# Attention heads of the routed rows only: one-hot products in place of the full head mix, and a new order beside the scan

## What was changed

The rank of each token among the 16 of its image now also makes two one-hot matrices on VectorE. `pick` selects, from the heads of each image, the four routed tokens while the product turns them to features: 128 slots (32 images of 4 ranks) in place of 512 rows. Wo is applied to the 128 slots. The result is split into a high and a low fp32r part, and `place` spreads the slots back to the four tiles of rows. The order of all three engines' lists beside the scan changes too. The constants grow by 185 columns.

```diff
+            def rank_products():
+                pe.wait_ge(ld_cst, 16)
+                pe.wait_ge(rank_ready, 1)
+                nc.tensor.matmul(rank_of_row, rank_spread.rearrange("b q c t -> b (q c t)"), group_of_batch,
+                                 start=False, stop=True, skip_group_check=True)
+                nc.tensor.matmul(rank_of_slot, of_batch, rank[:, :],
+                                 start=False, stop=True, skip_group_check=True).then_inc(rank_done, 1)
-            def heads_to_features(n):
+            def pick_heads(n):
                 pe.wait_ge(o_rows_ready, n + 1)
+                pe.wait_ge(pick_ready, 1)
                 for i in range(4):
-                    ins = tr(bank[6 + n][:, i * P:(i + 1) * P], head_rows[:, n, i * P:(i + 1) * P])
-                ins.then_inc(o_done, 1)
+                    ins = nc.tensor.matmul(bank[6 + n][:, i * 32:(i + 1) * 32], head_rows[:, n, i * P:(i + 1) * P],
+                                           pick[:, 4 * n + i].rearrange("p e r -> p (e r)"), start=True, stop=True)
+                ins.then_inc(picked_done, 1)
+            def mix_picked():
+                pe.wait_ge(ld_wo, 16)
+                pe.wait_ge(picked_act, 1)
+                pe.wait_ge(picked_dve, 1)
+                for c in range(C):
+                    ins = nc.tensor.matmul(mixed_slots, picked[:, c], wo_in[:, c], start=(c == 0), stop=(c == C - 1),
+                                           skip_group_check=True)
+                ins.then_inc(mixed_done, 1)
+            def place_mixed(t, last=True):
+                pe.wait_ge(place_ready, 1)
+                slots = place[:, TPT * t:TPT * (t + 1)].rearrange("p t b -> p (t b)")
+                pe.wait_ge(mixed_hi, 1)
+                nc.tensor.matmul(mix_dst(t), slots, y_hi, start=False, stop=False, skip_group_check=True)
+                pe.wait_ge(mixed_lo, 1)
+                ins = nc.tensor.matmul(mix_dst(t), slots, y_lo, start=False, stop=last, skip_group_check=True)
+                if last:
+                    ins.then_inc(y_done, 1)
-            def mix_heads(t, last=True):
-                ...
-                for c in range(C):
-                    for k in range(TPT):
-                        ins = nc.tensor.matmul(mix_dst(t)[B * k:B * k + B], oT[:, :, c, TPT * t + k], wo_in[:, c], start=False,
-                                               stop=(last and c == C - 1), skip_group_check=True)
...
             scores(0)
-            ternary_transposes()
             scan_step(7)
             scores(1)
             scan_step(8)
+            ternary_transposes()
+            rank_products()
             mix_states(1)
+            probs_to_keys(0)
+            mix_skip(1)
+            probs_to_keys(1)
+            attend(0)
             scan_step(9)
-            mix_skip(1)
-            probs_to_keys(0)
+            attend(1)
+            pick_heads(0)
             scan_step(10)
-            probs_to_keys(1)
+            pick_heads(1)
             scan_step(11)
-            attend(0)
+            mix_picked()
             scan_step(12)
-            attend(1)
-            heads_to_features(0)
             mix_states(2)
-            heads_to_features(1)
+            place_mixed(0)
+            place_mixed(1)
             scan_step(13)
-            mix_heads(0)
-            mix_heads(1)
-            mix_heads(2)
+            place_mixed(2)
+            place_mixed(3, last=False)
             scan_step(14)
-            mix_heads(3, last=False)
             scan_step(15)
...
             tanh_step(7)
+            tanh_step(8)
+            exp_half(0)
             copy_after(tern_T, 1, ternT_hi[:].rearrange("p k n -> p (k n)"), bank[3][:, :], ternT_hi_s)
-            exp_half(0)
-            tanh_step(8)
...
             exp_half(1)
+            copy_after(pT_done, 1, pT[:, 0:512], bank[6][:, :], pT_ready)
+            copy_after(pT_done, 2, pT[:, 512:1024], bank[7][:, :], pT_ready)
+            mask_by_row()
             tanh_step(9)
-            mask_by_row()
-            copy_after(pT_done, 1, pT[:, 0:512], bank[6][:, :], pT_ready)
+            copy_after(picked_done, 1, picked_part(0), picked_heads(0), picked_act)
+            down_weights_hi(0)
             tanh_step(10)
-            copy_after(pT_done, 2, pT[:, 512:1024], bank[7][:, :], pT_ready)
+            gated_rows(0)
+            gated_rows(1)
             tanh_step(11)
-            down_weights_hi(0)
-            gated_rows(0)
+            copy_after(mixed_done, 1, y_hi, mixed_slots, mixed_hi)
             tanh_step(12)
-            gated_rows(1)
             down_weights_hi(2)
-            heads(0)
-            act.wait_ge(ld_cst, 16)
-            nc.scalar.copy(had[:].rearrange("p k n -> p (k n)"), hadamard).then_inc(had_ready, 1)
+            nc.scalar.activation(table[:, :], neg_half[:, 0:1], ACT.Gelu)
             tanh_step(13)
-            nc.scalar.activation(table[:, :], neg_half[:, 0:1], ACT.Gelu)
             down_weights_hi(4)
             gated_rows(2)
+            tanh_step(14)
             gated_rows(3)
-            tanh_step(14)
...
             norm2(0)
-            for j in range(FJ):
+            gelu(0, 0)
+            nc.scalar.copy(had[:].rearrange("p k n -> p (k n)"), hadamard).then_inc(had_ready, 1)
+            for j in range(1, FJ):
                 gelu(0, j)
...
+            def pick_matrix():
+                ...
+                n_is = step(nc.vector.tensor_tensor(is_rank[:], rank_of_row.unsqueeze(2).to_broadcast([P, groups, TOPK]),
+                                                    ranks.unsqueeze(1).to_broadcast([P, groups, TOPK]), ALU.is_equal))
+                after(n_is)
+                nc.vector.tensor_tensor(pick, is_rank[:].unsqueeze(2).to_broadcast([P, groups, pairs, TOPK]),
+                                        pair_of_row.unsqueeze(1).unsqueeze(3).to_broadcast([P, groups, pairs, TOPK]),
+                                        ALU.mult).then_inc(pick_ready, 1)
+            def place_matrix():
+                nc.vector.scalar_tensor_tensor(place, rank_of_slot.unsqueeze(2).to_broadcast([P, T, B]), slot_rank,
+                                               slot_of_batch.unsqueeze(1).to_broadcast([P, T, B]),
+                                               ALU.is_equal, ALU.mult).then_inc(place_ready, 1)
+            def picked_features(n):
+                dve.wait_ge(picked_done, n + 1)
+                nc.vector.tensor_copy(picked_part(n), picked_heads(n)).then_inc(picked_dve, 1)
+            def split_mixed():
+                dve.wait_ge(mixed_hi, 1)
+                lo_part(y_lo, mixed_slots, y_hi).then_inc(mixed_lo, 1)
...
             n = step(nc.vector.tensor_tensor(eq[:], other, own, ALU.is_equal))
-            turn(6)
             after(n)
...
             nc.vector.tensor_scalar(m_bt[:, :], rank[:, :], TOPK - 0.5, None, ALU.is_lt).then_inc(ranked, 1)
+            nc.vector.tensor_tensor(rank_spread[:], rank[:, :].unsqueeze(1).unsqueeze(2).to_broadcast([B, NT, C, T]),
+                                    place_of_batch.unsqueeze(2).unsqueeze(3).to_broadcast([B, NT, C, T]),
+                                    ALU.mult).then_inc(rank_ready, 1)
+            turn(6)
             turn(7)
             shift(0, shift_max(0))
             turn(8)
             shift(1, shift_max(1))
+            n_sum0 = sums(0)
+            pick_matrix()
+            n_sum1 = sums(1)
+            scale_heads(0, n_sum0)
             turn(9)
-            n_sum0 = sums(0)
+            scale_heads(1, n_sum1)
             turn(10)
-            n_sum1 = sums(1)
-
+            picked_features(1)
+            place_matrix()
             turn(11)
             ...  (c_rows from the mask, then the low part of the ternary weights)
-            scale_heads(0, n_sum0)
+            split_mixed()
             turn(12)
-            scale_heads(1, n_sum1)
-            heads(1)
-            turn(13)
...
             add_mixed(0)
+            turn(13)
+            norm2(0)
             turn(14)
-            norm2(0)
             turn(15)
```

More of the change, by code:

```diff
@@ L51, in shape_constants @@
     spread = (np.arange(P)[:, None] % T == np.arange(P)[None, :] % T).astype(np.float32)
+    slot = np.arange(R // NT)
+    slot_batch, slot_rank = slot // TOPK, slot % TOPK
+    batch = np.arange(P)
+    of_batch = (batch[:, None] == slot_batch[None, :]) & (batch[:, None] < B)
+    group_of_batch = (batch[:, None] // NT == np.arange(B // NT)[None, :]) & (batch[:, None] < B)
+    place_of_batch = batch[:, None] % NT == np.arange(NT)[None, :]
+    row = np.arange(P)
+    pair = (row % (C * T) // T)[:, None] == (np.arange(C * NT) // NT)[None, :]
+    pair = pair & ((row // (C * T))[:, None] == (np.arange(C * NT) % NT)[None, :])
+    routing = np.concatenate([of_batch, group_of_batch, place_of_batch, slot_batch[:, None] == np.arange(B)[None, :],
+                              slot_rank[:, None], np.repeat(np.arange(TOPK)[None, :], P, 0), pair], axis=1)
```

(85 more changed lines are left out.)

## What the kernel has to compute

```python
scores = (x @ Wg)[..., 0] + bg[0]
_, idx = jax.lax.top_k(scores, 4)                  # 4 of 16 tokens of each image
mask = zeros((B, T), bool).at[arange(B)[:, None], idx].set(True)
xn = layernorm(x)
attn_out = (att @ vv).transpose(0, 2, 1, 3).reshape(B, T, D) @ Wo
h = tanh(h @ A.T + xt @ Wb); y = h @ Wc + Dp * xt  # scan, 16 steps; y stacked: ssm_out
x2 = x + (attn_out + ssm_out) * m + x * skip_gate * (1 - m)
out = x2 + gelu(layernorm(x2) @ W1 + b1) @ W2 + b2
# then: layernorm(h + out), Hadamard turn, 4-bit rows, ternary weights, layernorm
```

## Baseline

| | |
|---|---|
| median of 3 runs | 98.36 us (96.97 to 99.14) |
| profiled execution: its time, its span | 97.61 us, 95.8 us |
| TensorE busy (products / weight loads) | 84.3 us (88%) / 72.5 us (76%) |
| VectorE busy | 65.7 us (69%) |
| ScalarE busy | 48.8 us (51%) |
| GpSimd busy | 49.2 us (51%) |
| chain that ended last, by engine | TensorE 65%, VectorE 11%, GpSimd 9%, ScalarE 4% |
| TensorE busy, 40 to 44 and 44 to 48 us | 4.00 and 4.00 us |
| TensorE busy, 48 to 52 and 52 to 56 us | 3.75 and 3.88 us |

### One profiled run, no edit

The page is one execution under the profiler, slowest core; times in us unless marked ns, Lnnn a source line. Parts: engine busy times, 40 slices in busy tenths (PEclk is TensorE's granted clock), DMA queues, the critical chain, the costliest instruction groups (busy, mean ns, idle before and its releaser), DMA issues.

```text
span 95.8 us, 2998 instructions
## 1 busy us (share of the span) xinstructions
PE 84.3 (88%) x1209; PEld 72.5 (76%) x1209; DVE 65.7 (69%) x173; ACT 48.8 (51%) x119; POOL 49.2 (51%) x70
## 2 busy tenths in 40 slices
PE   3997999999998997999989999999999999994300
PEld 2366999998876776979879699979999999872200
DVE  4858786749866849888636799699447665668520
ACT  0446670051345584478759447990737934255400
POOL 7702256542505999992992496988203351014410
PEclk9999999999999999999999999999999999999965
DMA  1999899999970532100000000000000000100121
GB/s 16 383 386 343 164 329 216 248 304 282 261 272 10 142 86 58 42 24 0 7 0 7 0 3 7 0 0 0 0 0 7 0 0 4 54 0 0 27 87 50
DMA packets 9581, 9.15 MB, mean 95 GB/s; under 512 B 3552, under 2 KB 8544, under 8 KB 9568
## 3 DMA queue, kind: packets, MB, share of 16 engines
q1 hardware_dynamic: 8704, 8.05, 29.4%
q10 hardware_dynamic: 816, 0.79, 2.4%
q0 software_dynamic: 48, 0.13, 0.5%
HBM read 7.65 MB, written 0.52 MB: 85 GB/s over the span
## 4 chain that ended last, share of the span: by engine, by line
PE 65%; DVE 11%; POOL 9%; issue 5%; ACT 4%; POOLq 1%; DVEq 0%
PE bank L375 32%; PE bank L367 11%; PE bank L430 5%; POOL ternary_space L1441 4%; PE bank L468 4%; PE bank L480 4%; PE bank L494 3%; PE bank L590 2%; ACT early_r L821 2%; DVE early L1228 2%; POOL fw_in L1496 2%; PE bank L617 1%; POOL early_r L1459 1%; DVE x L1212 1%; PE bank L511 1%
## 5 line engine op out<-in xcount | busy, mean ns | idle before, releaser
L375 PE MATMUL bank<-early_r 128*128 128x256 f32 x88 | 12.3, 288 | 1.3 <-ACT early_r L981 0.8
L375 PEld LDWEIGHTS bank<-early_r 128*128 128x128 f32 x88 | 11.1, 190 | 2.0 <-ACT early_r L981 1.2
L375 PE MATMUL bank<-late_r,w_hi 128*128 128x256 f32 x64 | 11.6, 286 | 0.0
L948 ACT ACTIVATE ff_space<-bank,b1c 128x256 f32<-128x256 f32 x16 | 8.0, 500 | 6.7 <-PE bank L375 6.7
L844 ACT ACTIVATE early<-turned_rows 128x64 f32<-128x64 f32 x16 | 4.1, 255 | 10.7 <-DVE turned_rows L1065 10.6
L375 PEld LDWEIGHTS bank<-late_r,w_hi 128*128 128x128 f32 x64 | 9.3, 189 | 0.1
L367 PE MATMUL bank<-cst,early 128*128 128x128 f32 x44 | 7.9, 295 | 1.1 <-DVE early L1303 1.0
L1419 POOL TENSOR_TENSOR rstd<-var,neg_half 128x1 f32<-128x1 f32 (+1 forms) x7 | 4.7, 672 | 7.7 <-DVE var L1079 4.0
L375 PE MATMUL bank<-w_hi,early_r 128*128 128x256 f32 x40 | 8.3, 286 | 0.0
L1027 DVE TENSOR_TENSOR early_r<-bank,early_r 128x512 fp32r<-128x512 f32 x10 | 6.6, 686 | 2.2 <-ACT early_r L821 2.0
L367 PEld LDWEIGHTS bank<-cst,early 128*128 128x128 f32 x44 | 5.3, 148 | 3.4 <-issue 1.5
(11 more groups left out here) (165 smaller groups left out, 222.0 us busy)
## 6 DMA issues: line engine op xcount, KB each, us to landing
ff_space<-in_L_attn_W_dram SPq DMA_DIRECT2D x2, 1024.0 KB, 8.4
early<-in_x_dram SPq DMA_DIRECT2D x3, 512.0 KB, 6.2
early<-in_L_tok_W_dram ACTq DMA_DIRECT2D x3, 256.0 KB, 3.5
x<-in_L_tok_pos_emb_dram SPq DMA_DIRECT2D x4, 128.0 KB, 7.0
out_dram<-early SPq DMA_DIRECT2D x4, 128.0 KB
cst<-in_consts_dram SPq DMA_DIRECT2D x1, 456.0 KB, 7.3
blocks<-k_rows SPq DMA_DIRECT2D x3, 128.0 KB, 3.7
a_in<-in_L_attn_A_dram SPq DMA_DIRECT2D x1, 256.0 KB, 6.9
```

Source lines behind the costliest of these rows:

```text
L375: ins = nc.tensor.matmul(dst, lhs[i][a], rhs[i][b], start=first and n == 0, stop=last and n == len(passes) - 1, skip_group_check=check)
L948: ins = nc.scalar.activation(dst, bank[j % 4][:, (j // 4) * D:(j // 4 + 1) * D], ACT.Gelu, bias=b1c[:, j:j + 1])
```

## Timing with the edit

Change in run time: +5.2%.

The changed kernel takes 103.09 us (median of 4 runs, 102.03 to 105.26) beside 98.59 us of the kernel before (4 runs): the ratio is 1.052, with a 95% interval of 1.029 to 1.075. It is slower.

The account below looks back on a forecast made before the run. The prediction took TensorE to be nearly full; from 98.4 us it took 0.5 for less work, added waits of 1.9, 1.2 and 0.8, and took off 0.9 of old waits: about 100.9 us, range 97.8 to 103.0.

Parts of the forecast that it names:

- a gain needs less TensorE work or fewer such waits: Premise: TensorE nearly full where the change acts; step 14 waits for its tanh only at about 53.5 us, behind add_mixed(0).
- a gain of about 0.5 us: TensorE work beside the scan: 4.6 us of mixing and transposes removed, 3.7 to 4.5 us of one-hot products added.
- the sum: Whole kernel, in us: 98.4 - 0.5 + 1.9 + 1.2 + 0.8 - 0.9, about 100.9.
- 3.9 us of new waits: TensorE idle time added before steps 12, 14 and 15: 1.2, 1.9 and 0.8 us.
- 0.9 of old ones: TensorE waits of the kernel before, claimed to vanish with the change: some 0.9 us.
- 0.3 was put: TensorE time of rank_products, counted among the added work: 0.3 us.
- 1.9 us before step 14: add_mixed(0), 2.6 us on VectorE, stands ahead of turn(13) with little TensorE work beside it: about 1.9 us idle.
- 1.2 before step 12: c_rows comes after turn(11), and two gated rows of 0.5 us wait for it ahead of tanh 11: about 1.2 us.
- 0.8 before step 15: norm2(0) stands ahead of turn(14), its inverse roots behind GpSimd's later hb2 sums: about 0.8 us.

## Review

### Why the prediction had the direction right and the size wrong

The forecast was 100.9 us, 97.8 to 103.0, slower; 103.09 us was measured, just above the range.

**Main cause.** The kernel's end hangs on the moment when VectorE can read tile 0's mixed sum, and on the chain from there: moments of two tiles, inverse roots on GpSimd, norm2, its transposes, the MLP. The change delays both. From the start of the scan's step 7 to that read it was 12.77 us before and 15.37 us after; from the read to the transposes 3.52 and 5.03 us; from there to the MLP's first product 1.56 and 2.04 us. These add to 4.6 us, of which 0.6 us are the ternary transposes, which stood ahead of step 7 before and stand behind it now; step 7 itself starts 0.4 us earlier (37.82 from 38.18 us), and the span grew by 4.4 us. With the same one-hot products in an order that brings tile 0's sum forward and takes the scan's turns out of that chain, the kernel took 99.30 us beside 97.69 us of the kernel before, so that 1.6 us of loss are left of 4.5. No product was taken out there.

**The step that failed: "a gain needs less TensorE work or fewer such waits", and with it the credit "a gain of about 0.5 us" for less work, and the clock, a term that the sum put at nothing.** The sum can be set against TensorE's windows from the products just ahead of step 7 (scores(0)) to the first product of up: first the kernel before, then the changed kernel, then the same one-hot products in the order that brings tile 0's sum forward (stretch, its length and busy time, granted clock, DMA share, GB/s).

```profile
36.05:56.03 19.98, 19.12 (x525) 1.00 0.06 16
36.08:60.26 24.18, 20.65 (x485) 0.93 0.06 13
35.41:57.01 21.60, 19.89 (x485) 1.00 0.06 15
```

The idle time of TensorE grew from 0.86 to 3.53 us (length less busy time), by 2.7 us, where 3.9 us of new waits less 0.9 of old ones were forecast: in sum that was nearly right. The work did not shrink by 0.5 us. With the one-hot products and the clock full, TensorE was busy for 19.89 us against 19.12, an estimated 0.8 us more (ends of products are modelled). The rank products alone took 0.54 us where 0.3 was put. The clock, which the sum did not have, took 0.7 us. These three, 2.7, 0.8 and 0.7 us, make up the 4.2 us by which the stretch grew; the sum had 2.5.

The reason why removed work could not pay for added work is that TensorE was full before, but partly with work that nobody waited for. With 21 of the 24 Wo products of tiles 1 to 3 left out of the kernel before, an estimated 2.1 us of TensorE, it took 98.22 us beside 98.19 us (ratio 0.991 to 1.006): the time saved came back, for the most part, as a wait of 1.50 us before step 15. What the change adds (rank products, two picks of 1.01 us by their starts against eight transposes of 1.0 us in all, Wo on the slots, the split) stands ahead of tile 0's sum; most of what it removes stood behind it. The Trainium skill, "Perfetto Trace Analysis", section "Identifying the Most-Contended Engine", advises to optimise the engine with the highest occupancy first, and says that TensorE's matmul busy time is no good measure of how close a kernel is to the roofline. For this stretch the advice would have misled, as 2.1 us less work on the fullest engine gained nothing that could be measured, and the measurement decides.

**The new waits: the places were right, the sizes too large.** Forecast were 1.9 us before step 14, 1.2 before step 12 and 0.8 before step 15; the trace shows 1.65, 0.78 and 0.42 us. Each has the cause that was named. Of the old waits, 0.49 us ahead of the ternary transposes are gone, but 0.68 us ahead of step 7 stand in their place. With c_rows, the factors of the gated rows, moved up alone, the wait before step 12 is gone and tile 0's sum comes 0.87 us earlier.

**norm2(0) ahead of turn(14) was taken for a wait of step 15 and is more.** It puts turn(14), a tanh and step 15 between norm2(0) and its transposes. With each turn one place earlier the stretch from sum to transposes fell from 5.03 to 3.48 us, although the wait before step 14 only moved to step 15 (1.80 us), and the kernel took 100.44 us. Some 1.1 us of that is the turn's: with c_rows moved up, where GpSimd's roots were on time and the clock fell only behind this stretch, it was 4.60 us.

**The clock was missing from the sum.** Behind the wait of 1.65 us before step 14 the granted clock stood at 0.50, the 1.2 GHz level, from 57 to 60 us; mix_states(3) shows 1.48 us instead of 1.13. With the waits filled by products that nothing reads, the clock stayed at 1.00 and the MLP's first product came 0.7 us earlier; the kernel took 102.33 us, too near to 103.09 for the medians to show it. The Trainium skill, "TensorE: Matmul & The Clock Gate", section "Part 1: The HAM clock gate", says that a clock gate, driven by how busy the array has lately been, switches between these two levels; the trace agrees, at 0.50 and 1.00.

**Order or one-hot products?** Both; how they share the loss is not settled. The new order with the old full mix took 100.81 us beside 97.69 us, 3.1 us of 4.5 (by its interval about 2.4 to 5.0). The one-hot steps come on top by delaying tile 0's sum by another 0.97 us (15.37 against 14.40 us from step 7) and by leaving step 14 nothing to hide behind: its wait of 1.65 us is all but gone with the full mix, and the clock stays full.

### What to carry to other kernels

Before work is removed from the busiest engine, ask who waits for it: leave it out of the kernel before, put nothing in its place, and time that; 2.1 us left out gave nothing here. Work that is compacted into one shared product has to be complete before the first tile can go on, so follow the first tile's date, not the sum of the work. In lists that are taken in order, keep a loop's turn out from between two links of the chain that ends last, and start early whatever a third engine must finish ahead of that chain.

### What the runs showed of the hardware that was not expected

- The clock fell after a wait of 1.65 us before step 14 in the changed kernel, and after one of 1.68 us (then one of 0.39) with c_rows moved up; it stayed at 1.00 over waits of 1.80 us (each turn one place earlier) and 1.50 us (Wo products left out). The length of the last wait alone does not tell.
- A product with 128-column fp32 weights and 32 columns of data takes 0.126 us a pass by the starts (eight in 1.01 us), no less, or little less, than a transpose's pass with 128 columns in the kernel before (0.125 to 0.15 us: four in 0.50, 0.53 and 0.59 us). A quarter of the columns saved little here, where each product has weights of its own, and an fp32 product shows as two passes where a transpose shows as one.
